# Second experts' sums in column groups, their means' product in column groups, the gates' product in four row groups, second weights in a space of their own

**Profile.** How to read it: one execution, slowest core, us unless ns; L and a number is a source line. 1 busy time by engine, 2 the same in 40 slices (tenths; PEclk the granted TensorE clock), 3 DMA queues, 4 the chain that set the end, 5 groups by cost and what they waited for, 6 DMA issues and landing times. The chain is left out here.

```text
span 3343.1 us, 64313 instructions
## 1 busy us (share of the span) xinstructions
PE 2810.1 (84%) x21142; PEld 1541.1 (46%) x21143; DVE 2134.1 (64%) x4024; ACT 1557.8 (47%) x3274; POOL 1030.0 (31%) x1355
## 2 busy tenths in 40 slices
PE   8978699999999999997699577588888888739998
PEld 4445134333334433332599455355555555413336
DVE  6745677877777787773222355677777777547762
ACT  2235266666666666664355122354444444414440
POOL 0023102222222222223333456235556555620000
PEclk9989599999999999999799789788988898769996
DMA  2034522232232223210322233333323232031133
GB/s 83 1 109 181 113 42 38 49 50 41 44 53 49 42 48 51 41 27 11 115 61 62 60 105 100 108 49 60 65 56 64 60 65 56 27 112 52 51 68 114
DMA packets 208763, 215.88 MB, mean 65 GB/s; under 512 B 32832, under 2 KB 184704, under 8 KB 208512
## 3 DMA queue, kind: packets, MB, share of 16 engines
q1 hardware_dynamic: 181632, 176.20, 22.9%
q0 software_dynamic: 14336, 25.72, 2.9%
q10 hardware_dynamic: 12560, 10.81, 1.1%
HBM read 129.29 MB, written 81.90 MB: 63 GB/s over the span
## 5 line engine op out<-in xcount | busy, mean ns | idle before, releaser
L1586 ACT ACTIVATE attn_exps<-attn_sbank 128x392 f32<-128x392 f32 x1600 | 704.8, 503 | 465.1 <-PE attn_sbank L1503 460.4
L1631 DVE TENSOR_REDUCE attn_mx<-attn_rot 128x1 f32<-128x784 f32 x768 | 722.5, 968 | 188.2 <-PE attn_rot L1516 185.3
L2333 ACT ACTIVATE dil_exps<-dil_sbank 128x512 f32<-128x512 f32 x512 | 289.4, 597 | 365.6 <-PE dil_sbank L2231 362.2
L1503 PE MATMUL attn_sbank<-attn_q,attn_k 99*128 99x392 bf16 x1536 | 449.8, 333 | 10.9 <-ACT attn_exps L1586 9.7
L1516 PE MATMUL attn_rot<-attn_k,attn_q 96*128 96x392 bf16 x1536 | 401.7, 344 | 68.0 <-DVE attn_mx L1631 39.3
L2389 DVE TENSOR_REDUCE dil_mx<-dil_rot 128x4 f32<-128x1024 f32 x256 | 307.7, 1219 | 73.8 <-PE dil_rot L2241 71.6
L1543 PE MATMUL attn_acc<-attn_exps,attn_v 128*32 128x392 f32 x3584 | 350.9, 503 | 0.0
L1503 PEld LDWEIGHTS attn_sbank<-attn_q,attn_k 99*128 99x128 bf16 x1536 | 148.7, 98 | 269.9 <-ACT attn_exps L1586 134.6
L2707 PE MATMUL silu_ph<-silu_route_w,silu_xT 128*128 x424 | 237.7, 645 | 20.5 <-issue 12.9
L1516 PEld LDWEIGHTS attn_rot<-attn_k,attn_q 96*128 96x128 bf16 x1536 | 117.5, 99 | 274.6 <-DVE attn_mx L1631 179.1
L2241 PE MATMUL dil_rot<-dil_k,dil_q 96*128 96x256 bf16 x1024 | 176.7, 302 | 79.1 <-DVE dil_mx L2389 50.0
(11 more groups left out here) (372 smaller groups left out, 4698.5 us busy)
## 6 DMA issues: line engine op xcount, KB each, us to landing
attn_q<-q_pieces SPq DMA_DIRECT2D x192, 98.0 KB, 3.4
attn_k<-k_pieces SPq DMA_DIRECT2D x192, 98.0 KB, 4.8
silu_x<-silu_rows SPq DMA_DIRECT2D x212, 64.0 KB, 1.8
dil_q<-dil_q_pieces SPq DMA_DIRECT2D x192, 66.0 KB
dil_k<-dil_k_pieces SPq DMA_DIRECT2D x192, 66.0 KB
q_pieces<-qkv_piece SPq DMA_DIRECT2D x16, 588.0 KB, 3.1
k_pieces<-qkv_piece SPq DMA_DIRECT2D x16, 588.0 KB, 3.2
v_rows<-qkv_v SPq DMA_DIRECT2D x16, 476.0 KB, 3.8
```

The source lines that it names most:

```text
L1503: ins = nc.tensor.matmul(into[:, 0:HS], k_[t.side][g][:, j, c * P:(c + 1) * P], q[t.side][g][:, j, cols], start=True, stop=True)
L1586: nc.scalar.activation(e_[:, n % NP, :], sbank[(n + t.side) % 3][:, 0:HS], ACT.Exp, scale=A_DIM ** -0.5).then_inc(s_ex, 1)
L1631: nc.vector.tensor_reduce(into, rot[b][:, :, 0:HS], AX.XY, ALU.max).then_inc(s_free, 1)
L2333: nc.scalar.activation(e_[:, k % NP, :], sbank[k % 3][:], ACT.Exp, scale=D_DIM ** -0.5).then_inc(s_ex, 1)
```

**Starting point.**

| what | us |
|---|---|
| time, median of 3 runs | 3344.51 (3342.84 to 3352.91) |
| the profiled execution: time, span | 3344.9, 3343.1 |
| second experts' stage, VectorE's first instruction starts at | 2974.94 |
| first SiLU starts at | 2984.41 |
| sums over tokens start at | 3252.99 |
| means' product starts at | 3279.90 |
| last product starts at, its first addition starts at | 3297.50, 3299.22 |
| last addition starts at, lasts | 3337.33, 0.97 |
| granted TensorE clock, 3240 to 3251, as a share of full | 1.00 |
| granted clock, 3256 to 3276 | 0.50 |
| granted clock, 3280 to 3298 | 0.92 |
| granted clock, 3310 to 3334 | 0.50 |
| load of a 128x128 square, one pass: median in the tile loop, in the sums | 0.14, 0.33 |

**Task.**

```python
gate_logits = x @ gate_weight.T                      # E = 16, D = 128
top_vals, top_idx = jax.lax.top_k(gate_logits, 2)
routing_w = jax.nn.softmax(top_vals, axis=-1)
mask = jnp.any(top_idx[:, :, None] == jnp.arange(E)[None, None, :], axis=1)
h = jax.nn.silu(jnp.einsum('td,efd->tef', x, w1))    # F = 512
counts = jnp.sum(mask, axis=0)
h_sum = jnp.einsum('tef,te->ef', h, mask.astype(h.dtype))
h_mean = h_sum / jnp.maximum(counts, 1)[:, None]
y_mean = jnp.einsum('ef,edf->ed', h_mean, w2)
out = jnp.einsum('tk,tkd->td', routing_w, y_mean[top_idx])
```

**Patch.** The sums take a block of 32 columns of ones as the stationary operand and the accumulators (128x512) as the moving one, four experts in the four column groups of one bank. Each bank is copied to SBUF and turned, 128 columns at a time, by products with a matrix that picks rows 0, 32, 64 and 96. The scaled means go into a zeroed space with a stride of 33, so that for each expert 32 columns hold its mean in its own column; the four chunks of the hidden dimension multiply in four column groups of one bank, and a product with `comb` adds the four groups and puts the result in all four row groups. The second weights have their own space; ScalarE issues their 16 loads and the gates' 4 loads ahead of its tiles. The gates lie by image modulo four in four row groups, and the last product of each image uses its group's 16 rows. The loops of `finish` are written out.

```diff
--- before.py
+++ after.py
@@ -2633,23 +2633,23 @@
     with ExitStack() as stack:
         m = Mem(nc, stack, "silu")
         two = range(2)
-        w2 = w1[:, :, :].rearrange("p e (c d) -> p e c d", c=4)
+        w2 = m.sb("w2", [P, E, 4, P])
         acc = m.sb("acc", [TILE, E, FF])
         ident = m.sb("ident", [P, P])
-        only = m.sb("only", [P, E, E])
-        onesc = m.sb("onesc", [P, 1])
+        comb = m.sb("comb", [P, P])
+        row_pick = m.sb("row_pick", [P, 4])
+        onesc = m.sb("onesc", [P, 32])
         cnt = m.sb("cnt", [P, E])
         rcnt = m.sb("rcnt", [P, E])
-        scaled = m.sb("scaled", [P, E, E])
-        sums = m.sb("sums", [P, E, 4])
-        mean = m.sb("mean", [P, E, 4, E])
+        sums = m.sb("sums", [P, 4, FF])
+        mean = m.sb("mean", [P, 4, E * 33])
+        quarters = m.sb("quarters", [P, P])
         x = [m.sb(f"x{n}", [TILE, P]) for n in range(NX)]
         xT = [m.sb(f"xT{n}", [P, TILE]) for n in two]
         h = [m.sb(f"h{n}", [TILE, FF]) for n in two]
         px = [m.ps(f"px{n}", [P, BANK]) for n in two]
         ph = [m.ps(f"ph{n}", [P, BANK]) for n in two]
-        psum_ = m.ps("psums", [P, BANK])
-        pm = m.ps("pm", [P, BANK])
+        psum_ = [m.ps(f"psums{n}", [P, BANK]) for n in range(4)]
         s_w = m.sem("weights")
         s_w2 = m.sem("w2_loaded")
         s_z = m.sem("zeroed")
@@ -2660,7 +2660,11 @@
         s_h = m.sem("silu_ready")
         s_acc = m.sem("accumulated")
         s_sum = m.sem("sums_ready")
+        s_sumc = [m.sem(f"sums_copied{n}") for n in two]
+        s_turn = m.sem("sums_turned")
         s_mean = m.sem("means_ready")
+        s_q4 = m.sem("quarter_products_ready")
+        s_q4c = m.sem("quarter_products_copied")
         s_y = m.sem("means_product_done")
         s_ch = m.sem("chain")
 
@@ -2669,22 +2673,20 @@
             @block.sync
             def _(sp):
                 sp.dma_start(ident[:], a["ident"]).then_inc(s_w, 16)
-                sp.dma_start(only[:], a["only"].broadcast_to([P, E * E]).rearrange("p (a b) -> p a b", a=E)).then_inc(s_w, 16)
+                sp.dma_start(comb[:], a["comb"]).then_inc(s_w, 16)
+                sp.dma_start(row_pick[:], a["row_pick"]).then_inc(s_w, 16)
 
                 def tile(t):
                     move_tiles(sp, ex, t, table, xs, x, s_x, s_px)
 
                 first_tiles(sp, ex, table, xs, x, s_x)
                 run_tiles(sp, NT, tile)
-                sp.dma_start(gates_t[:], gates_d).then_inc(s_gates, 16)
-                sp.wait_ge(s_ph, NT)
-                for e in range(E):
-                    sp.dma_start(w2[:, e], a["L3_w2"][e].rearrange("(c f) d -> f c d", c=4)).then_inc(s_w2, 16)
-                sp.wait_ge(s_gates, 16)
+                sp.wait_ge(s_gates, 64)
+                sp.wait_ge(s_w2, 16 * E)
 
             @block.tensor
             def _(pe):
-                pe.wait_ge(s_w, 32)
+                pe.wait_ge(s_w, 48)
                 pe.wait_ge(s_early, 16 * E)
 
                 def turn(t, lo, x_loads):
@@ -2709,16 +2711,23 @@
                 turn(0, 0, 1)
                 run_tiles(pe, NT, tile)
                 pe.wait_ge(s_acc, NT)
-                for e in range(E):
+                for n in range(4):
+                    for r in range(4):
+                        ins = nc.tensor.matmul(psum_[n][32 * r:32 * r + 32, :], onesc[:], acc[:, 4 * n + r, :], start=True, stop=True)
+                    ins.then_inc(s_sum, 1)
+                for n in range(4):
+                    pe.wait_ge(s_sumc[n % 2], n // 2 + 1)
                     for c in range(4):
-                        ins = nc.tensor.matmul(psum_[:, 4 * e + c:4 * e + c + 1], acc[:, e, c * P:(c + 1) * P], onesc[:], start=True, stop=True)
-                ins.then_inc(s_sum, 1)
+                        ins = nc.tensor.matmul(px[0][:, E * c + 4 * n:E * c + 4 * n + 4], sums[:, n, c * P:(c + 1) * P], row_pick[:], start=True, stop=True)
+                ins.then_inc(s_turn, 1)
                 pe.wait_ge(s_mean, 1)
                 pe.wait_ge(s_w2, 16 * E)
                 for e in range(E):
                     for c in range(4):
-                        ins = nc.tensor.matmul(pm[0:E, 0:P], mean[:, e, c, :], w2[:, e, c, :], start=(e == 0 and c == 0), stop=(e == E - 1 and c == 3))
-                ins.then_inc(s_y, 1)
+                        ins = nc.tensor.matmul(px[1][32 * c:32 * c + 32, 0:P], mean[:, c, 32 * e:32 * e + 32], w2[:, e, c, :], start=(e == 0), stop=(e == E - 1))
+                ins.then_inc(s_q4, 1)
+                pe.wait_ge(s_q4c, 1)
+                nc.tensor.matmul(ph[0][:, 0:P], comb[:], quarters[:], start=True, stop=True).then_inc(s_y, 1)
 
             @block.scalar
             def _(act):
@@ -2730,11 +2739,19 @@
                             act.wait_ge(s_acc, t - 1)
                         nc.scalar.activation(h[n][:], ph[n][:, :], ACT.Silu).then_inc(s_h, 1)
 
+                for e in range(E):
+                    act.dma_start(w2[:, e], a["L3_w2"][e].rearrange("(c f) d -> f c d", c=4)).then_inc(s_w2, 16)
+                for r in range(4):
+                    act.dma_start(gates_t[32 * r:32 * r + E, :, :], gates_d[:, :, :].rearrange("e (i r) s -> r e i s", r=4)[r]).then_inc(s_gates, 16)
                 run_tiles(act, NT, tile)
+                for n in (1, 3):
+                    act.wait_ge(s_sum, n + 1)
+                    nc.scalar.activation(sums[:, n, :], psum_[n][:, :], ACT.Copy).then_inc(s_sumc[1], 1)
 
             @block.vector
             def _(dve):
                 nc.vector.memset(acc[:], 0.0)
+                nc.vector.memset(mean[:], 0.0)
                 nc.vector.memset(onesc[:], 1.0).then_inc(s_z, 1)
                 dve.wait_ge(s_z, 1)
 
@@ -2759,24 +2776,27 @@
 
                 copy_x(0, 0)
                 run_tiles(dve, NT, tile)
-                dve.wait_ge(s_w, 32)
-                ch = Chain(dve, s_ch, 0, 4)
+                ch = Chain(dve, s_ch, 0, 2)
                 ch.link(nc.vector.tensor_scalar(cnt[:], counts[:], 1.0, None, ALU.max))
                 ch.link(nc.vector.reciprocal(rcnt[:], cnt[:]))
-                ch.link(nc.vector.tensor_tensor(scaled[:], only[:], rcnt[:, :].rearrange("p (o e) -> p o e", o=1).broadcast_to([P, E, E]), ALU.mult))
-                dve.wait_ge(s_sum, 1)
-                ch.link(nc.vector.tensor_copy(sums[:, :, :].rearrange("p e c -> p (e c)"), psum_[:, 0:4 * E]))
-
-                for c in range(4):
-                    ins = nc.vector.tensor_tensor(mean[:, :, c, :], scaled[:], sums[:, :, c:c + 1].broadcast_to([P, E, E]), ALU.mult)
-                ins.then_inc(s_mean, 1)
+                ch.done()
+                for n in (0, 2):
+                    dve.wait_ge(s_sum, n + 1)
+                    nc.vector.tensor_copy(sums[:, n, :], psum_[n][:, :]).then_inc(s_sumc[0], 1)
+                dve.wait_ge(s_turn, 1)
+                own = mean[:, :, :].rearrange("p c (e x) -> p c e x", x=33)[:, :, :, 0]
+                by = rcnt[:, :].rearrange("p (o e) -> p o e", o=1).broadcast_to([P, 4, E])
+                nc.vector.tensor_tensor(own, px[0][:, 0:4 * E].rearrange("p (c e) -> p c e", c=4), by, ALU.mult).then_inc(s_mean, 1)
+                dve.wait_ge(s_q4, 1)
+                nc.vector.tensor_copy(quarters[:], px[1][:, 0:P]).then_inc(s_q4c, 1)
                 dve.wait_ge(s_y, 1)
-                nc.vector.tensor_copy(ymean[:], pm[0:E, 0:P]).then_inc(s_z, 1)
+                nc.vector.tensor_copy(ymean[:], ph[0][:, 0:P]).then_inc(s_z, 1)
                 dve.wait_ge(s_z, 2)
 
 
 def finish(nc, R, gates_t, ymean, out):
 
+    E = SILU.n
     out_v = out.rearrange("b c h w -> c b (h w)")
     with ExitStack() as stack:
         m = Mem(nc, stack, "finish")
@@ -2789,27 +2809,26 @@
 
             @block.tensor
             def _(pe):
-                with pe.Fori(0, B // 4) as i:
-                    for j in range(4):
-                        pe.wait_ge(s_add, 4 * i + j + 1)
+                for i in range(B // 4):
+                    for r in range(4):
+                        if i > 0:
+                            pe.wait_ge(s_add, 4 * i - 3 + r)
                         for h in range(2):
-                            ins = nc.tensor.matmul(pa[j][:, h, 0:HS], ymean[:], gates_t[:, 4 * i + j, h * HS:(h + 1) * HS], start=True, stop=True)
+                            ins = nc.tensor.matmul(pa[r][:, h, 0:HS], ymean[32 * r:32 * r + E, :], gates_t[32 * r:32 * r + E, i, h * HS:(h + 1) * HS], start=True, stop=True)
                         ins.then_inc(s_p, 1)
 
             @block.vector
             def _(dve):
-                dve.sem_inc(s_add, 4)
-                with dve.Fori(0, B // 4) as i:
-                    for j in range(4):
-                        dve.wait_ge(s_p, 4 * i + j + 1)
-                        r = R[:, 4 * i + j, :].rearrange("p (h n) -> p h n", h=2)
-                        nc.vector.tensor_tensor(r, pa[j][:, :, 0:HS], r, ALU.add).then_inc(s_add, 1)
```

(17 more changed lines are left out.)

**Estimate beforehand.** TensorE was taken to set the pace at the kernel's end, with the additions doing so in the last product after the change. Sum: 3344.5 - 15 - 7 - 20 + 8 = 3310.5 us; predicted 3311 us, range 3298 to 3328.

**After the run.** New time over old: 0.9876, so faster.

| | before | after |
|---|---|---|
| time, median of 4 runs each, us | 3347.60 (3342.84 to 3352.91) | 3304.07 (3302.32 to 3313.93) |
| ratio after to before, 95% interval | | 0.9876 (0.9849 to 0.9902) |
| the profiled execution: time, span, us | 3344.9, 3343.1 | 3305.8, 3304.0 |

The changed kernel is 1.2% faster, by 43.5 us between the medians. Where the time went is read from the starts in the two timelines; "clearing" is VectorE's memset of the accumulators, its first instruction in the stage.

What follows compares the result with a forecast made beforehand.

Steps and rivals of the forecast that it cites:

- Sums, 15 us less: Sums at the kernel's end: 32 overlapping passes (4 us), 32 square loads and one copy, 11 us instead of 27 with scaling.
- its own remark that half of the loads hide under copies: In the sums: 32 square loads at about 0.2 us each, half of them under the copies.
- Means' product, 7 us less: Means' product: 128 passes in column groups at 60 ns each, two copies and the combining product, 9 instead of 16 us.
- Last product, 20 us less: Last product in four row groups: about 10 us, additions set the pace at 16 times 1.03 us; 46 us become about 26.
- That row groups overlap as column groups do: Last product: assumed, with no row showing it; then it falls to about 10 us even at the low clock.
- Late start of the tiles, 8 us: Stage start: ScalarE's issues take about 18 us against 9.96 us idle, so the tile loop starts some 8 us late.
- That the load is free apart from the queue: Second weights' load at the stage's start: hidden behind the slow sums before, it would otherwise not cost time.
- The case for slower: Last product stays at 40 us without overlap, weight stream starves tile loads for 35 us: about 3357 us; slower 0.03.

**Why the prediction was right, and where its sizes were off.**

The forecast was 3311 us, 34 us less than 3344.5; 3304.07 us were measured, 43.5 us less than the 3347.60 of the kernel before beside it. The main cause of the gain is that the passes of three products now overlap in TensorE's row and column groups, where they came one behind another. With the last product put back into one row group, the stretch from its start to the end was 45.2 us, as before, against 22.4; with the means' product in one column group its stretch was 17.8 us against 7.7; with the sums out of column groups theirs was 18.6 us against 7.7. These three put-backs are read from one profile each. Of the 52.4 us that the three stretches lost, the overlap alone is thus 22.8, 10.1 and 10.9 us. Most of the rest is in the sums: moving the accumulator's rows past a block of ones, instead of loading 128 squares for one column each, gave 6.1 us without any overlap.

Point by point, with the prediction's size first. The durations are those of the changed kernel's profile.

- **Sums, 15 us less; measured 19.2 less.** It put 11 us in place of 27, which is 16 less and not 15, and the 11 (4, plus 32 loads at 0.2, plus a copy) does not use its own remark that half of the loads hide under copies; 7.7 us were measured. The overlapping passes took 3.6 us (estimated 4). The 32 turning passes took 3.7 us, 0.12 us each, where 0.2 us had been taken from the old sums: those ran mostly at the half clock, while the new stretch kept the full clock (1.00). The four copies hid behind the products: TensorE's idle time ahead of the turning passes is 0.0. The new stretch was taken 3.3 us too long, for a duration read at the wrong clock and for a copy that hides.
- **Means' product, 7 us less; measured 10.0 less.** 128 passes took 5.4 us, 0.042 us each, where 0.06 was estimated, so 2.3 us less than the 7.7 in its sum; with two copies, the combining product and the way into the next stage the stretch is 7.7 us. This holds though the granted clock averaged 0.68 in it and 0.92 in most of the old one.
- **Last product, 20 us less; measured 23.2 less.** That row groups overlap as column groups do was an assumption: nothing in the kernel before showed it, and the prediction said so. It held. At full clock 16 passes took 1.62 us, where 16 passes 0.327 us apart (an estimate, half of the 0.653 us at the half clock) would take 5.2; at the half clock they take 4.03 us with waits instead of 10.4. The prediction had the additions set the pace, at 1.03 us an image. The profile shows 1.01 us an image, but VectorE is busy for only 3.63 of the 4.03 us that four images take: by the timeline the ring of four buffers sets the pace. An image's product waits for the addition four images back, then takes 3.0 us, and the addition 0.97. The four passes of one image lie in one row group and so come one behind another: four times 0.653 us are 2.6 of the 3.0. That the size came out near is in this part luck; no run with more buffers tests the ring. From the first addition's start to the last one's end 15.8 us pass, close to the 16.5 forecast, and 1.6 ahead and 5.0 behind make 22.4. The prediction's own parts make 23.0 (1.7 ahead of the first addition, 16.5, and 4.8 behind the last, as before the change); its 26 had 3 us more without a source.
- **Late start of the tiles, 8 us; measured 8.7.** The size was right and its reason half so. It took ScalarE's 18 us of issues less the 9.96 us that ScalarE had been idle, and said that the load itself would cost nothing. The first SiLU came 7.6 us later after the clearing than before. With another engine issuing the loads (GpSimd early, or SyncE late) 2.2 us of that stayed, so ScalarE's queue is 5.3 of the 7.6; the added clearing of the means' space lasts 1.8 us. With the loads moved behind the tiles, the sums started 280.9 us after the clearing, against 286.8 us here and up to 288.9 us in four profiles with the same early loads. So loading 4.2 MB early from ScalarE cost 5.9 to 8.0 us. That the load is free apart from the queue is not borne out: with GpSimd issuing, one tile's rows came 8.3 us late and the sums started 291.9 us after the clearing, later than from ScalarE, although the first SiLU was 5.3 us earlier. That is one profile, of an execution 9.4 us above its kernel's median, so its size is uncertain; how ScalarE's 5.9 us split between queue and rows was not separated either.
- **Not in the sum:** the stretch ahead of the stage, untouched by the change, was 4.6 us longer in the profile after. It ranged over 12 us between the profiles of this study, so spans are compared by stage here.

The measured time lies within the range of 3298 to 3328 us. The mechanisms held, and the three gains were all too small: 19.2, 10.0 and 23.2 us came for 15, 7 and 20. The case for slower, a last product without overlap and the weight stream costing 35 us, had its mechanism right in one half: with the last product back in one row group its passes do take 39.5 us, yet that kernel took 3332.09 us against 3350.12 us before. The stream cost nowhere near 35 us: 5.9 to 8.0 us from ScalarE, 11.0 in the one profile with GpSimd (291.9 against 280.9 us).

The Trainium skill, "TensorE: Matmul & The Clock Gate", section "Part 3: Packing small matmuls — row/col tiling", gives 3.07 times for four row groups of 32 rows. Here, with 16 rows of each group in use, 16 passes at full clock took 1.62 us where 5.2 us is the estimate for one behind another, 3.2 times; the trace agrees. At the half clock, behind the ring of buffers, the 64 passes took 15.3 us against 39.5 us in one row group, 2.6 times.

The same section of the Trainium skill says that a load of weights overlaps running products only when the row group differs. The means' product does not fit it: its loads all use the same 128 rows and differ in column group, and TensorE spent 5.1 us on 128 loads within the same 5.4 us as on the 128 passes. In one column group these took 15.5 us.

**What to carry to other kernels.**

Where a product uses a quarter of the rows or makes a quarter of the columns, put neighbouring products in different groups of 32 before anything else: the passes stay as many and as long, and here their busy time fell to between a quarter and two fifths (14.0 to 3.6 us, 15.5 to 5.4 us, 39.5 to 15.3 us). Look then at what sets the pace next; here four images took 4.03 us in a ring of four buffers and 3.63 us in the additions, and the stores kept the DMA engines at a share of 1.02 meanwhile. Which of the three would hold next was not tested. A load that was hidden under a slow stretch has to be paid somewhere when that stretch shrinks: 16 us of weights cost 5.9 to 8.0 us at the stage's start and a wait of 10.3 us at its end, and the two kernels took the same time (3304.07 and 3304.79 us).

**What the runs showed that was not expected.**

Four row groups of only 16 rows each did not bring the full clock. The granted clock was 1.00 for the first 16 passes (1.62 us) and for the idle 1.0 us behind them, and fell as the next passes began (0.52 from 3284.3 to 3285 us); then it stayed at 0.50 to the last pass, though TensorE was busy without a gap for 13.7 us. With all passes in one row group (first pass at 3285.1 us) it was 1.00 up to 3287.6 us and 0.50 from 3288 us on, without such a gap. Before, with 128 square loads and one moving column each, it fell from 1.00 to 0.50 in the sums as well; in the changed kernel's profile it stayed at 1.00 through the sums and the turning. That is not certain to repeat: in the profiles with one row group and with GpSimd's issues, where this part is the same, the 32 turning passes took 5.05 and 4.97 us instead of 3.73.

In the one profile of it, issuing the same loads from GpSimd was not kinder to the tile rows than from ScalarE, though its 16 weight issues took 12.0 us against 14.2: TensorE's time without rows of a tile was 33.4 us in the stage against 25.3 to 27.7 us in the five profiles with ScalarE's issues. Why its loads were harder on the rows was not looked into further.
